# A four-layer graph network on one core: weight scatters in eights beside layer 1, self loops written earlier, and the last two node stages cut into chunks

**Profiler page.** The page is one execution under the profiler, slowest core; times in us unless marked ns, Lnnn a source line. Parts: engine busy times, 40 slices in busy tenths (PEclk is TensorE's granted clock), DMA queues, the critical chain, the costliest instruction groups (busy, mean ns, idle before and its releaser), DMA issues. The chain is left out here.

```text
span 9326.8 us, 121010 instructions
## 1 busy us (share of the span) xinstructions
PE 6357.5 (68%) x25371; PEld 4105.3 (44%) x25371; DVE 5116.9 (55%) x13777; ACT 1286.2 (14%) x3846; POOL 5644.6 (61%) x4337
## 2 busy tenths in 40 slices
PE   3777775017777725999962599999977977544442
PEld 2777674016666612444431344445533543333331
DVE  8888888517777788888856413440020012444445
ACT  0111110014444400000012100000000014000001
POOL 0677776687777778788888544444451000677770
PEclk6555555567777755555556899999988988555555
DMA  7888883638888823444431899999977845211110
GB/s 304 294 306 306 295 298 65 172 43 225 229 226 229 229 45 47 72 74 72 73 25 1 222 321 341 349 348 295 299 206 241 298 151 198 71 50 50 50 50 18
DMA packets 1322558, 1676.15 MB, mean 180 GB/s; under 512 B 591546, under 2 KB 1075255, under 8 KB 1295671
## 3 DMA queue, kind: packets, MB, share of 16 engines
q1 hardware_dynamic: 916010, 1132.20, 38.1%
q0 software_dynamic: 338688, 205.34, 14.8%
q10 hardware_dynamic: 67728, 337.08, 9.4%
HBM read 1194.15 MB, written 480.42 MB: 180 GB/s over the span
## 5 line engine op out<-in xcount | busy, mean ns | idle before, releaser
L342 POOL DMA_INDIRECT wgt_t<-wsum,idx x832 | 1395.6, 1677 | 1028.7 <-DMA wgt_t<-wsum,idx 742.6
L342 POOL DMA_INDIRECT cnt_t<-tot,idx x832 | 1497.2, 1799 | 411.7 <-issue 241.4
L338 POOL DMA_INDIRECT G<-rel_t,gi x880 | 890.2, 1012 | 1189.0 <-ACT gi L1180 921.2
L342 POOL DMA_INDIRECT rec_s<-slot,pos_i x896 | 920.5, 1027 | 510.5 <-issue 449.8
L2143 PE MATMUL pS<-At,Z 128*128 128x448 f32 x2800 | 1077.9, 541 | 77.7 <-DMA At<-cnt_t 77.0
L338 POOL DMA_INDIRECT Z<-kv_t,bw x880 | 930.3, 1057 | 279.7 <-issue 262.6
L1202 PE MATMUL pw<-oh,G 128*128 128x128 f32 x1760 | 574.3, 469 | 593.8 <-DVE oh L1218 386.3
L393 DVE SCALAR_TENSOR_TENSOR hit<-bk,keyC,bw 128x512 bf16<-128x512 f32 x832 | 580.8, 749 | 370.5 <-DMA bw<-wt_d 369.0
L2143 PEld LDWEIGHTS pS<-At,Z 128*128 128x128 f32 x2800 | 521.5, 189 | 588.5 <-issue 483.4
L1915 PE MATMUL pw<-oh,Y 128*128 128x128 f32 x1760 | 695.6, 499 | 106.1 <-DVE Y L1936 106.1
L1202 PEld LDWEIGHTS pw<-oh,G 128*128 128x128 f32 x1760 | 416.5, 320 | 752.2 <-issue 485.4
(11 more groups left out here) (407 smaller groups left out, 9794.8 us busy)
## 6 DMA issues: line engine op xcount, KB each, us to landing
At<-cnt_t SPq DMA_DIRECT2D x300, 1568.0 KB, 9.6
wgt_t<-zt ACTq DMA_DIRECT2D x100, 1568.0 KB
At<-wgt_t SPq DMA_DIRECT2D x100, 1568.0 KB, 8.4
cnt_t<-zt ACTq DMA_DIRECT2D x60, 1568.0 KB
bk<-key_d SPq DMA_DIRECT2D x266, 256.0 KB, 3.8
cnt_t<-zt SPq DMA_DIRECT2D x40, 1568.0 KB
Z<-q_t SPq DMA_DIRECT2D x880, 66.0 KB
u_d<-V SPq DMA_DIRECT2D x220, 256.0 KB
```

Source lines behind the costliest of these rows:

```text
L338: nc.gpsimd.indirect_dma_start(dst, None, table, bass.IndirectOffsetOnAxis(ap=idx.bitcast(U32), axis=0), bounds_check=bound[table.shape[0] ...
L342: nc.gpsimd.indirect_dma_start(table, bass.IndirectOffsetOnAxis(ap=idx.bitcast(U32), axis=0), src, None, bounds_check=bound[table.shape[0] ...
```

**Old kernel.**

| what | us |
|---|---|
| median of three runs | 9286.94 |
| the profiled execution, its own time | 9328.58 |
| its span | 9326.8 |
| busy PE / DVE / POOL / ACT | 6357.5 / 5116.9 / 5644.6 / 1286.2 |
| first count scatter after the gathers of layer 0 | at 3321.7 |
| last count scatter; first tile of counts loaded | at 5214.6; 5225.7 |
| last turned block of layer 1 (ends); end of its layer norm | at 6936.9; 6979.6 |
| last weight scatter; first tile of weights loaded | at 7029.3; 7043.7 |
| first node operation of layer 2 behind its product | at 7592.2 |

**Reference program.**

```python
x = ln(x + L0(x, edge_attr_64))       # attention over the edges, softmax per source node
x = ln(x + L1(x))                     # gelu(x @ Wp + bp); 3 times: h = A_norm @ (h @ W) + b, self loops added
x = ln(x + L2(x, edge_weight))        # agg = segment_sum(edge_weight * x[row], col)
                                      # leaky_relu((agg + x) @ W1.T + b1 + (agg * x) @ W2.T + b2)
x = ln(x + L3(x, edge_type_16, edge_weight))
                                      # W[t] = sum_b alpha[t, b] * weight[b]   (16 types, 8 bases)
                                      # h = segment_sum((x @ W[type])[col] * edge_weight, row) / degree
                                      # ln(h) * gamma + beta + bias + x @ w_self
```

**Change tried.**

- In the sort, three of four comparisons are now for counts and one for weights (84 groups and 28, before 56 and 56). The lists of the sorted edges take 12 groups of weights (before 14), so 40 groups of weights are compared ahead instead of 70. 36 groups of counts are sent before the gathers of layer 0 (before 45).
- The other 168 groups of weights are taken in pairs beside layer 1. VectorE compares the first group of a pair with all 1024 edges of the pair, the second with its own 512 for the sum and with the first 512 to find repeats, and sends these to spare rows. GpSimd sends the eight columns of a pair without a wait between them. The buffers are made larger for this, and those that layer 0 no longer needs are used again.
- The self loops are written by two transfers during the sort's placing, where before 50 transfers followed it.
- The stages between layer 2's product and the gathers of layer 3 become one loop over 25 chunks of two blocks, which also makes the self product of layer 3. `pL` takes both products of layer 2 in one sum.
- Behind the gathers, turning the sums back and the rest of layer 3 become one loop over ten steps of five blocks, with one store a step.

The diff, cut:

```diff
-    IN_SORT, IN_PASS, IN_SUMS, IN_LISTS = 56, 54, 100, 14
-    W_AHEAD = IN_SORT + IN_LISTS
+    IN_SORT, IN_PASS, IN_SUMS = 84, 54, 72
+    W_SORT, W_LISTS = 28, 12
+    W_AHEAD = W_SORT + W_LISTS
+    assert W_AHEAD % 2 == 0 and NCH % 2 == 0
...
-        realS = sb(top, "realS", [P, TS])
-        keyT = sb(top, "keyT", [P, TS // P, P])
+        late = sb(top, "late", [P, 4 * CH * P])
+        assert 2 * TS <= 4 * CH * P
+        realS = late[:, TS:2 * TS]
+        keyT = late[:, 0:TS].rearrange("p (k q) -> p k q", q=P)
...
+        def add_weight_pair(pool, g):
+
+            pool.wait_ge(s_wadd.h, s_wadd.at(16 * CH * g))
+            pool.wait_ge(s_wpair.h, s_wpair.at((g - W_AHEAD) // 2 + 1))
+            for k in range(CH * g, CH * g + 2 * CH):
+                scatter(wgt_t, idx[:, k:k + 1], wsum[:, k:k + 1], s_wadd)
...
-                                g = i * 2 + k % 2
                                 if u0 == 0:
-                                    inc = 16 if k < 2 else 32
+                                    inc = 16 if k < 3 else 32
                                     dve.wait_ge(pair_landed[k].h, pair_landed[k].at(i * inc + inc))
                                     dve.wait_ge(s_cmpd.h, s_cmpd.at(i * 4 + k))
                                 for u in range(u0, u0 + CH // 2):
-                                    if k < 2:
-                                        ins = count_equal(g, u, k)
+                                    if k < 3:
+                                        ins = count_equal(i * 3 + k, u, k)
                                     else:
-                                        ins = weigh_equal(g, u, k, k - 2)
+                                        ins = weigh_equal(i, u, k, 0)
...
+                        sp.wait_ge(s_z0.h, s_z0.at(16 * A_TILES))
+                        for half in range(2):
+                            own = bass.AP(cnt_t.tensor, half * (HB * (P * PITCH) + NB * P * PITCH),
+                                          [[PITCH, PU], [P * PITCH + PU, HB], [1, PU]])
+                            sp.dma_start(own, bc_mid(ident[0:PU, 0:PU], HB)).then_inc(s_self.h, 16)
...
-                    sp.wait_ge(s_z0.h, s_z0.at(16 * A_TILES))
-                    for b in range(NB):
-                        r0 = ((b // HB) * NB + b) * P
-                        sp.dma_start(tiles_of(cnt_t)[r0:r0 + PU, (b % HB) * PU:(b % HB + 1) * PU],
-                                     ident[0:PU, 0:PU]).then_inc(s_self.h, 16)
...
-        SENT = 45
+        SENT = 36
...
-            for k in range(W_AHEAD * CH, NC):
-                add_weights(pool, k)
+            for g in range(W_AHEAD, NCH, 2):
+                add_weight_pair(pool, g)
...
-                tmp = sb(c, "tmp", [P, 2, D])
+                tmp = early[:, 0:4 * D].bitcast(F32).rearrange("p (a d) -> p a d", a=2)
...
         class Weights:
 
-            PER_PASS = 35
-
-            def groups_of(self, m):
+            def __init__(self, c):
+                self.keys = sb(c, "pk", [P, 2, 2 * CH * P], I32)
+                self.w = [bw[:, :, :].rearrange("p a b -> p (a b)"), late[:, 0:2 * CH * P]]
+                hits = late[:, 2 * CH * P:4 * CH * P].bitcast(BF16)
+                self.wide = [hits[:, k * 2 * CH * P:(k + 1) * 2 * CH * P] for k in range(2)]
+                self.mask, self.kept = sb(c, "mask", [P, CH], I32), sb(c, "kept", [P, CH], I32)
+                self.again = sb(c, "again", [P, CH])
+                self.per_pass = -(-(NCH - W_AHEAD) // 2 // 5)
+
+            def pairs_of(self, m):
                 q, b = divmod(m, NB)
-                g = W_AHEAD + q * self.PER_PASS + b
-                return [g] if b < self.PER_PASS and g < NCH else []
+                t = q * self.per_pass + b // 2
+                return [t] if b % 2 == 0 and b // 2 < self.per_pass and t < (NCH - W_AHEAD) // 2 else []
 
             def load(self, act, m):
-                for g in self.groups_of(m):
-                    load_weight_group(act, g)
+                for t in self.pairs_of(m):
+                    if t >= 2:
+                        act.wait_ge(s_wpair.h, s_wpair.at(t - 1))
+                    e0 = (W_AHEAD + 2 * t) * CH * P
+                    act.dma_start(self.keys[:, t % 2, :], key_d[e0:e0 + 2 * CH * P].unsqueeze(0)
+                                  .to_broadcast([P, 2 * CH * P])).then_inc(w_landed[t % 2].h, 16)
+                    act.dma_start(self.w[t % 2], wt_d[e0:e0 + 2 * CH * P].unsqueeze(0)
+                                  .to_broadcast([P, 2 * CH * P])).then_inc(w_landed[t % 2].h, 16)
 
             def compare(self, dve, m):
-                for g in self.groups_of(m):
-                    weigh_group(dve, g)
+                for t in self.pairs_of(m):
+                    g, done = W_AHEAD + 2 * t, s_kill.base + 7 * t
+                    a, b = [slice((g + k) * CH, (g + k + 1) * CH) for k in range(2)]
+                    keys, w = self.keys[:, t % 2, :].bitcast(F32), self.w[t % 2]
+
+                    def step(ins, j):
+                        ins.then_inc(s_kill.h, 1)
+                        dve.wait_ge(s_kill.h, done + j)
+
+                    dve.wait_ge(w_landed[t % 2].h, w_landed[t % 2].at(W_LISTS * 16 + 32 * (t // 2 + 1)))
+                    for k, cols in enumerate((a, b)):
+                        for u in range(CH):
+                            at = slice(cols.start + u, cols.start + u + 1)
+                            own = keyC[:, at].bitcast(F32)
+                            if k == 0:
+                                ins = dve.scalar_tensor_tensor(self.wide[u % 2], keys, own, w, ALU.is_equal, ALU.mult,
+                                                               accum_out=wsum[:, at])
+                                if u % 2:
+                                    step(ins, 1 + u // 2)
+                            else:
+                                ins = dve.scalar_tensor_tensor(
+                                    self.wide[u % 2][:, 0:CH * P].rearrange("p (a b) -> p a b", b=P),
+                                    keys[:, 0:CH * P].rearrange("p (a b) -> p a b", b=P), own,
+                                    bc_mid(ones[:, :], CH), ALU.is_equal, ALU.mult, accum_out=self.again[:, u:u + 1])
+                                ins = dve.scalar_tensor_tensor(
+                                    self.wide[u % 2][:, CH * P:2 * CH * P], keys[:, CH * P:2 * CH * P], own,
+                                    w[:, CH * P:2 * CH * P], ALU.is_equal, ALU.mult, accum_out=wsum[:, at])
+                                if u % 2:
+                                    step(ins, 3 + u // 2)
+                    dve.wait_ge(s_cadd.h, s_cadd.at(16 * NC))
+                    dve.tensor_tensor(self.kept[:, :], idx[:, b], spill[:, CH:2 * CH], ALU.bitwise_xor)
+                    step(dve.tensor_scalar(self.mask[:, :], self.again[:, :], 0.0, -1.0, ALU.is_equal, ALU.mult), 5)
+                    step(dve.tensor_tensor(self.kept[:, :], self.kept[:, :], self.mask[:, :], ALU.bitwise_and), 6)
+                    step(dve.tensor_tensor(idx[:, b], self.kept[:, :], spill[:, CH:2 * CH], ALU.bitwise_xor), 7)
+                    dve.sem_inc(s_wpair.h, 1)
...
-        def pre2(dve, link):
-            link(dve.tensor_tensor(Z[:, :, :], Y[:, :, :], X[:, :, :], ALU.mult))
-            link(dve.tensor_tensor(Y[:, :, :], Y[:, :, :], X[:, :, :], ALU.add))
-
-        dve_stage(pre2)
-        node_mm(Y, [(w_n1[:, :], V, ACT.Copy, False)])
-        node_mm(Z, [(w_n2[:, :], Y, ACT.Copy, False)])
-
-        def post2(dve, link):
-            link(dve.tensor_tensor(V[:, :, :], V[:, :, :], Y[:, :, :], ALU.add))
-            affine(dve, link, V, None, 0)
-            affine(dve, link, V, None, 1)
-            link(dve.scalar_tensor_tensor(V[:, :, :], V[:, :, :], 0.2, V[:, :, :], ALU.mult, ALU.max))
-            link(dve.tensor_tensor(V[:, :, :], V[:, :, :], X[:, :, :], ALU.add))
-            ln_dve(dve, link, s_rq, s_sd, V, X)
-
-        dve_stage(post2, rows=(I["L2_gnn_b1"], I["L2_gnn_b2"]), n_ln=1)
-
-
+        CB = 2
+        CHUNKS = NB // CB
+        QS = NT * D // 512
         rel_v = rel_t.rearrange("(p b t) d -> p b (t d)", b=NB, t=NT)
-        node_mm(X, [(w_rel[:, k * 512:(k + 1) * 512], rel_v[:, :, k * 512:(k + 1) * 512], ACT.Copy, True)
-                    for k in range(NT * D // 512)])
-        window_sum(rel_t, grel_i, wS, locS, firstS, Y)
-        node_mm(X, [(w_self[:, :], V, ACT.Copy, False)])
-
-        def post3(dve, link):
-            link(dve.tensor_scalar(degs[:, :], degs[:, :], 1e-12, None, ALU.max))
-            link(dve.reciprocal(degs[:, :], degs[:, :]))
-            link(dve.tensor_tensor(Y[:, :, :], Y[:, :, :], bc_last(degs[:, :], D), ALU.mult))
-            ln_dve(dve, link, s_rq, s_sd, Y, Z)
-            affine(dve, link, Z, 0, 1)
-            affine(dve, link, Z, None, 2)
-            link(dve.tensor_tensor(Z[:, :, :], Z[:, :, :], V[:, :, :], ALU.add))
```

(146 more changed lines are left out.)

**Forecast.** It took GpSimd's indirect transfers to bound the kernel until the last weight scatter, then TensorE and the serial node stages. Terms 150 + 30 + 65 = 245 us, taken as 225, gave 9060 us, range 8960 to 9170.

**Outcome.** Change in run time: -2.7%.

| what | before | after |
|---|---|---|
| median us | 9286.19 (9277.65 to 9290.86, 4 runs) | 9034.42 (9021.1 to 9040.19, 4 runs) |
| ratio, 95% interval | | 0.9728 (0.9711 to 0.9745) |
| the profiled execution, its own time; its span | 9328.58; 9326.8 | 9040.19; 9038.2 |
| busy PE / DVE / POOL / ACT | 6357.5 / 5116.9 / 5644.6 / 1286.2 | 6316.0 / 5649.9 / 5738.8 / 1204.3 |

The kernel is 252 us faster by the medians. The profiled execution of the kernel before was 42 us longer than its median, so the two traces differ by 288 us.

What follows compares the result with a forecast made beforehand.

Steps and rivals of the forecast that it cites:

- 150 us at the first tile of weights: Before layer 3's gathers: the weight tiles start 150 us earlier, also losing the 65 us they waited for scatters.
- the first loop: Stages up to the memset before layer 3's gathers, 360 us: pipelined as 25 chunks of 11 to 14 us, save about 30.
- The first gather of layer 0: Before layer 0's gathers: the stores bound the first gather, near 1960 instead of 2097.4, 140 us earlier.
- The other reason given: Before layer 0's gathers: the change takes away GpSimd's 49.1 us wait for the self loops.
- Layer 1, forecast to start 185 us earlier: Start of layer 1: some 185 us earlier, from the earlier gather and fewer scatters between the passes.
- where 50 were forecast: Between the passes: 821 scatters replace 872, 110 us at the old pace, of which landing waits take back about 60.
- to grow by 60 us: Between the passes: waits for landings take back about 60 of the 110 us from fewer scatters.
- Eights at 20.5 us a pair: Layer 1's weight scatters: 14.8 us issue plus the same landing wait, 84 eights in 1720 us, no longer ending last.
- 95 us for TensorE behind VectorE's comparisons: Layer 1: comparing a pair costs 11.7 us against TensorE's 10.8 for two tiles; turned blocks wait 95 us more.
- The slower case: Layer 1: double-size loads stretch comparisons to 20 us per two tiles, TensorE loses 350 us more, 9410 us; slower 0.05.
- where 90 were forecast: End of layer 1: 90 us earlier, after the earlier start and TensorE's added waits behind comparisons.
- The tail, forecast 65 us: Tail from 9115.3, 212 us before: ten steps of 14 us and a short last store save about 65.

**Why the prediction was right.**

The change is 252 us faster than before (9034.42 us against 9286.19), where 226 were forecast (9060 us). The main cause is twofold, and the parts were measured apart. The two chunked loops on both sides of layer 3's gathers, put into the kernel before without the rest, gave 142 us. The rest of the change, above all the new order of GpSimd's scatters, gave the other 101 us, the difference to 9135.72 us with the chunked loops alone (what is missing to 252 is that the kernel before took 9286 us beside the one and 9278 beside the other). The new order gains only because of the eights: with one more landing wait in each pair of weight groups, so that they go in fours, the kernel took 9280.22 us in its one run, 246 us more than the change and 144 us more than the chunked loops alone. What eights would give in the old order, no run shows.

The total came near partly by luck. The forecast added up 150 us at the first tile of weights, 30 us for the first loop and 65 us for the second, and took 225 us of the 245 without giving a reason. Against the kernel with the chunked loops alone, the first term measured 97 us, and against the kernel before the loops saved 76 and 70. Two errors of about 50 us cancelled each other.

- *The first gather of layer 0, forecast 140 us earlier, at 1960.* It came 152 us earlier than in the trace of before and 140 us earlier than with the chunked loops alone, at 1945.1. Most of it comes from fewer scatters here: with 45 groups of counts before the gathers again instead of 36, it came at 2031.6 and the kernel took 9118.39 us, 84 us more. The other reason given, that the wait of 49.1 us for the self loops falls away, is nearly void. Written during the placing, the self loops hold the load queue for 22.68 us and the key load behind them for 18.79 us, and VectorE waits 36.53 us for its keys, so the sort ends later. With the self loops put back behind the sort the kernel took 9052.08 us, only 18 us more, with overlapping intervals. The forecast left out that the sort itself became shorter: with the self loops put back, GpSimd had ended the placing at 1447.4, against 1475.4 in the kernel with the chunked loops alone.
- *Layer 1, forecast to start 185 us earlier.* Its first tile was loaded 227 us earlier than in the trace of before, 210 us earlier than with the chunked loops alone (5208.7 to 4998.5). The sum went by GpSimd's transfers; but these were done first, and layer 0's own last operation, at 4998.0, let layer 1 go. From the last gather to the last count scatter it took 77 us less than in the trace of before, where 50 were forecast. GpSimd's waits for landings there were to grow by 60 us and grew by 29, from 60.5 to 89.1 us: the waits of the counts rose from 25 to 89, but the weights that are sent between them no longer waited, where before they waited 35 us.
- *Eights at 20.5 us a pair, so that the weights no longer end last.* This step failed. A pair took 22.7 us (1908.7 us for 84). The wait was 5.2 us (435.0 / 84), a little less than the 5.7 taken, but one transfer with its issue took 2.14 us (1178.4 and 257.6 us for 672) instead of 1.85. The 1.85 us is the pace of scatters that nothing holds, 1.54 and 0.30 us; beside the comparisons of the kernel before it was already 1.96 (900.2 and 187.9 us for 554). VectorE's comparisons hold the scatters, as said below, and the change makes more and longer ones. The norm of layer 1 was done at 6810.9 and the last weight scatter started only at 6888.1. From the last count scatter to the last weight scatter it took 94 us longer than before (1908.7 against 1814.7), since 672 scatters stand there instead of 552.
- *95 us for TensorE behind VectorE's comparisons.* TensorE waited 80.9 us for VectorE's reads of the turned blocks, in line with the 11.4 us that the comparisons of a pair took, from 5504.25 to 5515.60 (11.7 in the sum). The slower case, loads that stretch them to 20 us, did not come: VectorE waited 18.8 us in all for the weights of its pairs. A part was made up, because TensorE waited less for tiles of counts, 44.6 us instead of 103.5: from the first tile to the last turned block layer 1 grew by 59 us (1711 to 1770) and, having started earlier, its norm ended 169 us earlier, where 90 were forecast. None of this reached the end, as the last weight scatter started 77 us after the norm was done.
- *150 us at the first tile of weights.* It was loaded 142 us earlier than in the trace of before, but only 97 us earlier than with the chunked loops alone. The forecast of this point fits the first figure only because the profiled execution of before was 42 us longer than its median; and the 97 would have been fewer, had layer 1 not started earlier than forecast and so paid for a part of the slower scatters.
- *The first loop, forecast 30 us.* It saved 76 us: the term of the sum that was mis-sized most. Chunks took 10.5 us (25 stores from 7474.5 to 7725.5), where 11 to 14 were taken without a row that shows them. The granted clock in the loop was 1.00, with TensorE busy 89% of the time, while in the kernel before it fell to 0.50 when TensorE stood idle through the 70 us of the layer norm. How much of the 76 us comes from the clock and how much from the overlap, no run shows.
- *The tail, forecast 65 us.* It saved 70: ten steps of 13.0 us, of which VectorE waits for ScalarE's squares for 0.8 us each.

Scatters were slower where VectorE compared more: 1.77 us in the mean from 5280 to 6440 us of the kernel after (710.60 us for 402), against 1.61 us from 5280 to 6360 of the kernel before (515.60 for 320), with VectorE busy 69% and 35% of the time. The timelines of GpSimd and VectorE show why: 232 of the 235 scatters that started during a comparison there ended 1.4 us after it. Of the 402 scatters of the kernel after, 96 started during a comparison of 1024 edges and took 2.15 us in the mean, 139 started during one of 512 and took 1.78, and the other 167 took 1.55. The load of the transfer engines is not the cause: from 6440 to 6760 us they were busy 98% of the time but VectorE only 3%, and a scatter took 1.54 us (191.12 us for 124). In the layer norm behind layer 1 the transfer engines were busy 10% of the time, and a scatter that started at 6782.67, during an operation of 6.83 us on two tensors, took 8.08 us, while those that started during a reduction took 1.54.

The Trainium skill, on the page "SBUF — State Buffer" in the section "SBUF: two separate sides", says that the ports which VectorE and GpSimd share are an exclusive lock for a whole instruction, and that a VectorE operation takes it in a two-port mode, or with two inputs in SBUF against a GpSimd operation that reads SBUF. A scatter reads its sums and indices from SBUF. The trace agrees: the comparisons and the operations on two tensors in SBUF held the scatters, the reductions with one input did not.

**What to carry to other kernels.**

When scatters that must not overlap are bound by the wait for their landing, make the disjoint groups larger, and check what the comparisons for this cost the engine that makes them, and what they add to each scatter that starts beside them (here 1.54 us alone, 2.15 us during a comparison of 1024 edges). Before moving transfers from one stretch to another, find the chain that starts behind them: the same scatters cost 84 us more when they stood before the first gather. A wait that is removed by issuing a transfer earlier must be looked for again in the queue that now carries it.

**What the hardware showed that was not expected.**

Two transfers of 3125 short rows each, in a queue that also feeds a loop, held it for 22.68 us; the next load of 256 KB took 18.79 us to issue, where it took 0.35 to 1.46 us with the self loops elsewhere. Fifty transfers of the same rows, in a queue with nothing else to do, took 36.46 us to issue and cost GpSimd 49.3 us. Whether the number of the rows or their shortness holds the queue, no run shows.

A scatter of GpSimd does not run freely beside VectorE: started during an operation of VectorE on two tensors in SBUF, it ended 1.42 us after that operation, whether this took 0.75 or 6.83 us, and with the transfer engines nearly idle as well as full. Started during a reduction or with VectorE idle, it took 1.54 us.
